# A decoder layer on eight cores: wider diagonal products, an earlier turn of one weight block, more and earlier fillers, one folding step joined to another

**Trace summary.** One profiled execution on the slowest core, in us unless ns is written; L12 is line 12 of the kernel. 1 busy time (PEld: TensorE's weight loads), 2 busy tenths in 40 slices (PEclk: granted clock), 3 DMA queues, 4 the chain that ended last, 5 costly groups with the idle time before them and its releaser, 6 DMA issues.

```text
span 157.9 us, 3618 instructions; the slowest of 8 cores (155.3 to 157.9 us)
## 1 busy us (share of the span) xinstructions
PE 148.4 (94%) x1057; PEld 129.3 (82%) x1057; DVE 104.8 (66%) x278; ACT 93.2 (59%) x265; POOL 23.4 (15%) x36
## 2 busy tenths in 40 slices
PE   3899999699998999999999999999999999999973
PEld 3796566488986888999999999999899999998542
DVE  1306581544797868879778778788697787654532
ACT  0510595266578597487776776876867868745010
POOL 2403364018983000000000000000000000000110
PEclk9999885999999999999999999999999999999999
DMA  3899996100000000000000000000000000000000
GB/s 66 194 409 273 295 272 190 56 0 6 0 0 0 0 4 2 0 4 2 0 4 0 2 0 4 0 0 4 2 0 2 0 4 0 0 4 0 2 0 17
DMA packets 7136, 7.18 MB, mean 45 GB/s; under 512 B 781, under 2 KB 5966, under 8 KB 7118
## 3 DMA queue, kind: packets, MB, share of 16 engines
q1 hardware_dynamic: 7118, 6.96, 15.0%
HBM read 6.89 MB, written 0.07 MB: 44 GB/s over the span
## 4 chain that ended last, share of the span: by engine, by line
PE 85%; DVE 5%; issue 3%; POOL 2%; ACT 2%; DMA 1%; DVEq 0%; POOLq 0%; ACTq 0%
PE ps_zy L558 19%; PE ps_t L548 14%; PE ps_s L535 8%; PE ps_s L539 7%; PE ps_s L536 7%; PE ps_s L558 3%; PE ps_s L396 2%; PE ps_t L428 2%; PE ps_zy L584 2%; PE ps_t L388 2%; POOL rstd L272 2%; PE ps_s L411 2%; PE ps_s L422 2%; PE ps_zy L411 1%; PE ps_zy L515 1%
## 5 line engine op out<-in xcount | busy, mean ns | idle before, releaser
L792 ACT ACTIVATE pt_hi<-ps_t 128x512 fp32r<-128x512 f32 x64 | 33.1, 517 | 26.2 <-PE ps_t L548 25.2
L984 DVE TENSOR_REDUCE mx<-ps_s 128x1 f32<-128x288 f32 (+1 forms) x64 | 35.5, 572 | 13.5 <-PE ps_s L539 13.5
L1012 DVE TENSOR_TENSOR pt_lo<-ps_t,pt_hi 128x512 fp32r<-128x512 f32 x64 | 36.1, 581 | 3.6 <-ACT pt_hi L792 3.6
L781 ACT ACTIVATE probs<-ps_s,ebias 128x512 f32<-128x512 f32 (+1 forms) x64 | 37.7, 594 | 0.3 <-issue 0.3
L548 PE MATMUL ps_t<-ident,probs 128*128 128x128 f32 (+1 forms) x208 | 33.3, 273 | 0.6 <-ACT probs L781 0.4
L548 PEld LDWEIGHTS ps_t<-ident,probs 128*128 128x128 f32 (+1 forms) x208 | 24.8, 140 | 3.8 <-issue 1.3
L558 PE MATMUL ps_zy<-pt_hi,keys_hi 128*128 128x256 f32 (+1 forms) x91 | 26.3, 289 | 0.0
L535 PE MATMUL ps_s<-ctx_hi,qf_hi 128*128 128x288 f32 (+1 forms) x64 | 25.9, 404 | 0.2 <-ACT probs L781 0.2
L558 PE MATMUL ps_zy<-pt_lo,keys_hi 128*128 128x256 f32 (+1 forms) x91 | 26.0, 285 | 0.0
L558 PE MATMUL ps_zy<-pt_hi,keys_lo 128*128 128x256 f32 (+1 forms) x91 | 25.4, 280 | 0.0
L539 PE MATMUL ps_s<-ctx_hi,qf_lo 128*128 128x288 f32 (+1 forms) x64 | 22.1, 346 | 0.0
(11 more groups left out here) (176 smaller groups left out, 206.7 us busy)
## 6 DMA issues: line engine op xcount, KB each, us to landing
ctx_raw<-in_ctx_t SPq DMA_DIRECT2D x1, 800.5 KB, 10.6
keys_raw<-in_ctx_k SPq DMA_DIRECT2D x1, 768.0 KB
w_pq<-in_pq SPq DMA_DIRECT2D x2, 256.0 KB, 5.7
w_pk<-in_pk SPq DMA_DIRECT2D x2, 256.0 KB, 6.2
w_pv<-in_pv SPq DMA_DIRECT2D x1, 512.0 KB, 7.2
w_wq<-in_wq SPq DMA_DIRECT2D x1, 512.0 KB, 8.0
w_po<-in_po SPq DMA_DIRECT2D x1, 512.0 KB, 12.0
w_wk<-in_wk_t SPq DMA_DIRECT2D x1, 512.0 KB, 7.3
```

Source lines behind the costliest of these rows:

```text
L781: act.activation(probs[:, u % 2, CUTS[c]:CUTS[c + 1]], ps_s[:, c, 0:w], ACT.Exp, bias=ebias[:, u:u + 1], scale=TEMP, accum_out=sums[:, u, ...
L792: act.activation(hi, src, ACT.Copy).then_inc(pthi_done, 1)
L984: return dve.tensor_reduce(mx[:, u, c:c + 1], ps_s[:, c, 0:chunk_width(c)], AX.X, ALU.max)
L1012: dve.tensor_tensor(lo, src, hi.bitcast(F32), ALU.subtract).then_inc(ptlo_done, 1)
```

**Starting point.**

| | before |
|---|---|
| time, median of 3 runs | 158.44 us |
| span of the profiled execution, slowest core (5) | 157.9 us |
| spans of the eight cores | 155.3 to 157.9 us |
| PE busy | 148.4 us (94%) |
| PEld busy | 129.3 us (82%) |
| DVE busy | 104.8 us (66%) |
| ACT busy | 93.2 us (59%) |
| POOL busy | 23.4 us (15%) |
| chain that ended last, by engine | PE 85%, DVE 5%, issue 3%, POOL 2%, ACT 2% |

**Computes.**

```python
x = x + attn(layernorm(x))             # 16 heads of 64, causal, see below
x = x + xattn(layernorm(x), context)   # 16 heads of 64 over 1601 context rows
x = x + ffn(layernorm(x))              # 384 hidden columns, int32 weights / 127

# attn: x is (4, 256, 128)
logits = einsum('bhmk,bhnk->bhmn', Q, K) * sqrt(64), masked above the diagonal
key_weights = softmax(logits)
o = einsum('bhmm,bhmv->bhmv', key_weights, V)   # only the DIAGONAL of the weights
y = einsum('bhmv,hdv->bmd', o, P_o)

# xattn: Wq, Wk, Wv are (128, 16*64), Wo is (16*64, 128)
q, k, v = query @ Wq + bq, key @ Wk + bk, value @ Wv + bv
out = softmax(q k^T / 8) v, heads side by side, @ Wo + bo + query
return layernorm(out) * gamma + beta
```

**Patch.** The diagonal products get a stationary window of 128 columns out of `head_win` and add up in one place in PSUM, one column per head. The first block of w_wq is turned behind the second query projection, into `ps_t[0]`, and ScalarE copies it. Fillers multiply a tile of zeros that VectorE writes as its first instruction; there are 37 instead of 26 ahead of the first turn, 4 between the two turns, and 14 instead of 20 behind them. The value weights of pair 7 are folded together with those of pairs 5 and 6.

```diff
@@ -72,10 +72,10 @@
 
 
         ident = sb("ident", [P, P])
-        ident_b = sb("ident_b", [P, P], BF16)
+        ident_b, fill = sb("ident_b", [P, P], BF16), sb("fill", [P, P], BF16)
         mask_b = sb("mask_b", [P, 2, SQ], BF16)
         nhalf = sb("nhalf", [P, 2])
-        head_ones = sb("head_ones", [P, 2])
+        head_win = sb("head_win", [P, P + H])
         bk_heads, bq_heads = sb("bk_heads", [P, NP, 2]), sb("bq_heads", [P, 2])
 
         wq_turned, w_qk, kq_bias = sb("wq_turned", [P, P]), sb("w_qk", [P, 2, P]), sb("kq_bias", [P, 2])
@@ -147,7 +147,7 @@
         diag_mm, gap_done, ediag_done = sem("diag_mm"), sem("gap_done"), sem("ediag_done")
         vs_mm, os_done, ot_mm, ot_cp, ot_cp_dve, ys_mm, x1_done = (sem(n) for n in ("vs_mm", "os_done", "ot_mm", "ot_cp",
                                                                                      "ot_cp_dve", "ys_mm", "x1_done"))
-        fold_last = sem("fold_last")
+        fill_done = sem("fill_done")
         wqt_mm, wqt_cp, wqk_mm, wqk_cp = sem("wqt_mm"), sem("wqt_cp"), sem("wqk_mm"), sem("wqk_cp")
         fold_mm, vo_cp, bo_mm, bo_done = sem("fold_mm"), sem("vo_cp"), sem("bo_mm"), sem("bo_done")
         qc_mm, qc_act, qc_dve = sem("qc_mm"), sem("qc_act"), sem("qc_dve")
@@ -199,8 +199,9 @@
         def chunk_width(c):
             return CUTS[c + 1] - CUTS[c]
 
-        WARM = 26
-        FIRST_WARM = 20
+        WARM = 37
+        BETWEEN = 4
+        FIRST_WARM = 14
         FIRST_ORDER = (2, 0, 1, 3)
         TAIL_WARM = 22
         TG = -(-KT // 4)
@@ -282,9 +283,9 @@
             for t in range(2):
                 inverse_root(t, t)
 
-            then(pool.memset(head_ones[:, :], 0.0))
-            then(pool.memset(head_ones[0:DK, 0:1], 1.0))
-            pool.memset(head_ones[DK:P, 1:2], 1.0).then_inc(ones_done, 1)
+            then(pool.memset(head_win[:, :], 0.0))
+            then(pool.memset(head_win[0:DK, H - 2:H - 1], 1.0))
+            pool.memset(head_win[DK:P, H - 1:H], 1.0).then_inc(ones_done, 1)
             pool.wait_ge(ones_done, 1)
             then(pool.memset(bk_heads[:, :, :], 0.0))
             then(pool.memset(bq_heads[:, :], 0.0))
@@ -343,8 +344,6 @@
 
         @block.tensor
         def _(pe):
-            pe.wait_ge(ident_done, 1)
-
             def fold_values(first, last):
 
                 for p in range(first, last):
@@ -366,12 +365,18 @@
                               stop=True)
 
 
+            def fillers(n):
+
+                for _k in range(n):
+                    pe.matmul(ps_t[1][:, 0:P], fill[:, :], fill[:, :], start=True, stop=True)
+
+            pe.wait_ge(fill_done, 1)
+            fillers(WARM)
+            pe.wait_ge(ident_done, 1)
             pe.wait_ge(identb_done, 1)
-            for _k in range(WARM):
-                pe.matmul(ps_t[1][:, 0:P], ident_b[:, :], ident_b[:, :], start=True, stop=True)
-
-
             for t in range(2):
+                if t:
+                    fillers(BETWEEN)
                 pe.wait_ge(xn0_done, t + 1)
                 pe.transpose(ps_s[:, 3 - t, 0:P], xn0[:, t, :], ident[:, :]).then_inc(xt0_mm, 1)
 
@@ -419,8 +424,8 @@
                 pe.wait_ge(ones_done, 1)
                 pe.wait_ge(prod_done, k + 1)
                 for p in range(k * NP // 2, (k + 1) * NP // 2):
-                    mm = pe.matmul(ps_s[:, 0, 2 * p:2 * p + 2], qk_prod[:, p, :], head_ones[:, :], start=True,
-                                   stop=True)
+                    window = head_win[:, H - 2 - 2 * p:H - 2 - 2 * p + P]
+                    mm = pe.matmul(ps_s[:, 0, 0:P], qk_prod[:, p, :], window, start=(p == 0), stop=(p == NP - 1))
                 mm.then_inc(diag_mm, 1)
 
             def values(n):
@@ -428,8 +433,7 @@
                 pe.matmul(ps_t[n][:, :], xt0[:, 0:P], w_pv[:, n * BANK:(n + 1) * BANK], start=True,
                           stop=True).then_inc(vs_mm, 1)
 
-            for _k in range(FIRST_WARM):
-                pe.matmul(ps_t[1][:, 0:P], ident_b[:, :], ident_b[:, :], start=True, stop=True)
+            fillers(FIRST_WARM)
             pe.wait_ge(xt0_dve, 1)
             self_q(0)
             pe.wait_ge(xt0_act, 1)
@@ -438,6 +442,8 @@
             pe.wait_ge(mask_done, 1)
             logits(0)
             self_q(1)
+            pe.wait_ge(wq_got, 16)
+            pe.transpose(ps_t[0][:, 0:P], w_wq[:, 0:P], ident[:, :]).then_inc(wqt_mm, 1)
             self_k(2)
             self_k(3)
             logits(1)
@@ -446,20 +452,16 @@
             diagonal(0)
             diagonal(1)
             pe.wait_ge(pv_got, 16)
+            pe.wait_ge(wqt_cp, 1)
             values(0)
             values(1)
 
             pe.wait_ge(es_done, 12)
-            pe.wait_ge(wq_got, 16)
-            pe.transpose(ps_s[:, 2, 2 * P:3 * P], w_wq[:, 0:P], ident[:, :]).then_inc(wqt_mm, 1)
-
             pe.matmul(ps_s[:, 3, 0:P], ident[:, :], x_in[:, 0, :], start=True, stop=False)
             pe.wait_ge(po_got, 16)
 
             def turn_self(g):
                 pe.wait_ge(os_done, g + 1)
-                if g == 2:
-                    pe.wait_ge(wqt_cp, 1)
                 for c in range(2 * g, 2 * g + 2):
                     mm = pe.transpose(turned_bank(g)[:, (c % 2) * P:(c % 2 + 1) * P],
                                       o_self[:, c * P:(c + 1) * P], ident[:, :])
@@ -578,7 +580,6 @@
             def project(j):
 
                 pe.wait_ge(z_cp, j + 1)
-                pe.wait_ge(vo_cp, 5)
                 pe.wait_ge(y_added, j + 1)
                 for a in range(2):
                     mm = pe.matmul(ps_y[:, a * P:(a + 1) * P], z_sb[:, j % 2, a, :], w_vo[:, 2 * j + a, :],
@@ -590,7 +591,7 @@
 
             pe.wait_ge(xn_done, 1)
             pe.transpose(ps_t[0][:, 0:P], xn1[:, :], ident[:, :]).then_inc(xt_mm, 1)
-            fold_values(5, NP - 1)
+            fold_values(5, NP)
             pe.wait_ge(xt_cp, 1)
             for a in range(2):
 
@@ -637,15 +638,7 @@
                         pe.wait_ge(qflo_done, 5)
                         bk_share(4, NP, ps_z)
                     turn(u, 2)
-                    if u == 0:
-
-                        for a in range(2):
-                            rows = slice(a * DK, (a + 1) * DK)
-                            pe.matmul(ps_y[:, a * P:(a + 1) * P], w_wv[rows, NP - 1, :], w_wo[rows, NP - 1, :],
-                                      start=True, stop=True).then_inc(fold_last, 1)
-                            pe.wait_ge(fold_last, a + 1)
                     if u == 1:
-                        pe.wait_ge(vo_cp, 5)
                         fold_queries(5)
                     if u == 3:
                         pe.wait_ge(qflo_done, len(QF_PARTS))
@@ -722,6 +715,8 @@
                 act.wait_ge(qs_mm, n + 1)
                 act.activation(qs[:, 4 * n:4 * n + 4, :], ps_t[n][:, :].rearrange("p (c n) -> p c n", n=P),
                                ACT.Copy, scale=SHARP).then_inc(qs_done, 1)
+            act.wait_ge(wqt_mm, 1)
+            act.activation(wq_turned[:, :], ps_t[0][:, 0:P], ACT.Copy).then_inc(wqt_cp, 1)
             for g in range(GROUPS):
                 for i in range(4):
                     if g == GROUPS - 1 and i == 2:
@@ -767,9 +762,9 @@
             act.wait_ge(bias_got, 48)
             for p in range(4):
                 cross_bias(p, ps_s[:, CH - 1, p * P:(p + 1) * P])
-            act.wait_ge(fold_mm, NP - 1)
-            copy_vo(4, NP - 1, 0)
-            copy_vo(4, NP - 1, 1)
+            act.wait_ge(fold_mm, NP)
+            copy_vo(4, NP, 0)
+            copy_vo(4, NP, 1)
             round_queries(2)
 
             def exps(u, c):
@@ -815,10 +810,6 @@
                 round_turned(u, 2)
                 if u + 1 < H:
                     exps(u + 1, 0)
-                if u == 0:
-                    act.wait_ge(fold_last, 2)
-                    act.activation(w_vo[:, H - 2:H, :], ps_y[:, 0:2 * P].rearrange("p (a n) -> p a n", a=2),
-                                   ACT.Copy).then_inc(vo_cp, 1)
                 if u == 1:
                     round_queries(5)
             round_turned(H - 1, 3)
@@ -865,6 +856,7 @@
                                       ALU.mult).then_inc(done, 1)
 
 
+            dve.memset(fill[:, :], 0.0).then_inc(fill_done, 1)
             dve.memset(spare[:, :], 0.0).then_inc(spare_done, 1)
             dve.wait_ge(x_got, 16)
             normalise(0, [x_in[:, t, :] for t in range(2)], [xn0[:, t, :] for t in range(2)], xn0_done)
@@ -925,8 +917,6 @@
                               ps_s[:, 0, 0:H].rearrange("p (g j a) -> p g a j", a=2, j=2),
                               nmx[:, :].rearrange("p (g a j) -> p g a j", a=2, j=2), ALU.add).then_inc(gap_done, 1)
             inverted = invert_sums(first_twelve)
-            dve.wait_ge(wqt_mm, 1)
-            dve.tensor_copy(wq_turned[:, :], ps_s[:, 2, 2 * P:3 * P]).then_inc(wqt_cp, 1)
             weighed = weights(first_twelve, inverted)
             weigh_values(0, weighed)
             weigh_values(1, weighed)
```

**Outcome.** The edit saved 0.93% of the run time.

The changed kernel takes 0.9907 of the time of the kernel before, with a 95% interval of 0.9882 to 0.9933: about 1.5 us less than 158.4 us, where 3.0 us less had been forecast. Over all fifteen comparable runs of each the medians are 157.4 and 158.3 us, only 0.9 us apart.

What follows compares the result with a forecast made beforehand. TensorE was taken to bound the kernel nearly everywhere. For core 5, 1.5 + 0.1 + 1.0 + 0.7 = 3.3 us, less 0.3 for another slowest core, gave 158.44 - 3.0 = 155.4 us, range 153.9 to 157.3.

Steps and rivals of the forecast that it cites:

- The wider diagonal products keep the clock up: Self-attention value products: 128 moving columns hold the clock, 1.5 us off core 5, nothing on cores that never fell.
- The wider products themselves take 0.1 us less, 2.3 us instead of 2.45.: Diagonal products: 2.3 us against 2.45, 0.1 us less, or a little more where the clock was full.
- The gap before the first turn of the self-attention's result loses 1.0 us: Before o_self's first turn: without w_wq's copy, diagonal weights are ready earlier; 1.0 of 1.32 us won on every core.
- Six fillers fewer are 0.7 us, if w_pq has landed.: Fillers behind the turns: six fewer of twenty that took 2.34 us save 0.7 us, provided w_pq has landed.
- Folding pair 7 with the others is net nothing, since ScalarE's exponentials set the next scores.: Pair 7's serial fold of 1.09 us: exponentials set the next scores and its products move earlier, so net nothing.
- Another core may become the slowest, 0.3 us.: Across cores: one that kept its clock gains less and may become slowest; 0.3 us taken off the gain.
- That earlier work meets loads that have not landed: Turn of w_wq's block: if w_wq is late on some core, TensorE loses 4 us, ending near 159.4 us.

Runs made afterwards that it cites:

- two near ones: The changed kernel with ten loop fillers and later keys rounding, plus either two-column diagonal products (ratio 0.9844) or 26 late first fillers (ratio 0.9873).
- one of the near kernels: Two-column diagonal products put back in the changed kernel with ten loop fillers and later keys rounding; ratio 0.9844 to the kernel before.
- the repaired kernel: The changed kernel plus ten fillers in the loop's first pass and the keys rounded after w_vo's copies; 155.4, 155.8 and 157.0 us, ratio 0.9884.

**Why the prediction was wrong by half.**

**The main cause.** The forecast took the fall of TensorE's granted clock for something that one core had and that the wider products would end. The change ended it there and opened two other idle stretches behind which the clock falls, so that falls were as common as before: 43 of 152 cores showed one, after 26 of 96, and in 14 of the 15 comparable runs of the changed kernel the slowest core was one of them. The change makes a core without a fall 1.2 us shorter on average (154.5 us before, 153.3 after); most of the rest of the 3.0 us that were forecast was to come from the clock, and did not.

In one of the two stretches, the first pass of the cross-attention loop, TensorE now stands 1.21 us, where it stood 0.36; in the other it waits, 1.35 us on one core and 1.97 us in a kernel with the same wait, for a ScalarE copy that is queued behind the load of the keys. In the traces the granted clock falls to 0.50 behind each of them on single cores, for about 3 us or more, and cores with a fall had a median span of 155.2 us. At a rate of 43 in 152 all eight cores are spared in 7 of 100 runs (0.72 to the eighth power, an estimate that takes the cores as independent), so the slowest of eight nearly always pays.

With ten fillers in the first stretch, 2 of 30 cores fell; with the keys rounded later as well, 1 of 36. The ten comparable runs of that last kernel and of two near ones had a median of 155.9 us, against 157.4 us for the changed kernel and 158.1 to 158.3 us for the kernel before; 155.4 us had been forecast. Not all of that 1.5 us is the clock's: cores without a fall ended at 152.8 us instead of 153.3, which the later rounding of the keys brings by itself (152.9), and one of the near kernels still had falls on 8 of 48 cores and was no slower. How the 1.5 us divide between the falls and the earlier copies no run separates.

The Trainium skill, in its page TensorE: Matmul & The Clock Gate, Part 1, says that the clock is held at half by default and that activity releases it, judged in a window that runs free of the kernel, so that the same kernel changes its speed at other points in other runs. What the trace shows fits: the same 1.21 us stood on all eight cores of one execution, and the clock fell behind it on one.

Point by point:

- **The wider diagonal products keep the clock up** (1.5 us on the slowest core). Right as a mechanism: the two value products took 1.88 us instead of 3.45, and with the narrow products back in the repaired kernel 8 of 48 cores fell instead of 1 of 36, one of them with 3.66 us for the values. As a term of the time it was mis-sized: with the narrow products the repaired kernel took 0.9844 of the time before, with the wide ones 0.9884, and the intervals overlap. The 1.5 us were read from one execution of the kernel before that was worse than the others on record: four of its cores had a mean clock of 0.982 or less and the slowest took 157.9 us, while of the 96 cores counted in other runs none was below 0.988 and none in a comparable run ended after 156.9 us. Six of its cores also stood at a clock of 0.81 for some microseconds, which the forecast did not count: core 5, for which it added up 3.3 us, was 4.7 us shorter in the execution after.
- **The wider products themselves take 0.1 us less, 2.3 us instead of 2.45.** They took 2.02 us, 0.4 us less on core 5, which had stood at 0.81 there before; against a core at the full clock, which did the narrow ones in 1.92 us, they cost 0.1 us.
- **The gap before the first turn of the self-attention's result loses 1.0 us**, once VectorE's copy is out of the way. Right: 1.32 us became 0.21.
- **Six fillers fewer are 0.7 us, if w_pq has landed.** The condition failed on some cores: one waited 1.11 us for w_pq and began its first projection at 8.72 us, as before. What the fillers brought beside it had not been seen: TensorE was at full speed by then, and the projection took 1.13 us instead of 2.02. The rows for this stood in the trace before, as 117 ns for a filler on that core and 0.145 us for each instruction of a later projection. With the first fillers late again in the repaired kernel, three of eight cores took 1.7 to 2.0 us, and a core without a fall lost 0.3 us on average.
- **Folding pair 7 with the others is net nothing, since ScalarE's exponentials set the next scores.** This is the step that failed. It is right about the work: from the query fold ahead of it to the next scores a core without a fall took 3.35 us before and 3.25 after. But the fold had kept TensorE busy through a wait of other engines. Its removal cost nothing where it stood, and 1.4 us behind it on the core whose clock then fell (7.68 us from these scores to the next head's, against 6.29 on a core without a fall).
- **Another core may become the slowest, 0.3 us.** Far too little. The forecast treated the fall of the clock as something one core had and would lose; in the runs it is a chance that each core has (28% of them showed a fall after the change, 27% before), and two new stretches replaced the one taken away.
- **That earlier work meets loads that have not landed** was named for w_wq alone, as the way to a slower kernel. It cost 0.35 to 0.5 us on two cores. The keys mattered more: ScalarE waited for them on all eight cores, for 0.8 to 2.7 us on six, and TensorE up to 1.35 us behind it.

**What to carry to other kernels.**

Where the time is that of the slowest of eight cores, count on how many cores the clock falls over many runs, not only how long it lasts on one, and look for every stretch in which TensorE stands or does narrow products. Work that can be taken out of a wait is not free to take out: if it kept TensorE busy, put fillers in its place (with ten of them here the short falls went from 39 of 152 cores to none of 30). When a stage is made to end sooner, look at which in-order queue waits for a load right behind it, and move that wait behind the copies that TensorE needs.

**What the runs showed of the hardware.**

- The clock fell to 0.50 with TensorE counted as busy all the time, behind sixteen matmul instructions of two columns (1.92 us; one core traced, with the two repairs), and behind idle time as short as 0.69 + 0.52 us with one instruction of 0.30 us between. The Trainium skill, in TensorE: Matmul & The Clock Gate, under "HAM oscillation", gives as the rule to avoid idle gaps of the engine that are longer than these; here the measurement decides.
- At the start of the kernel the products run at half speed while the granted clock is told as 1.00 (core 5 before, 6.5 to 8.7 us): fillers of 117 ns against 68 ns, a first projection of 2.02 us against 1.13. The durations, not the clock's row, show this state.
- In the trace before, six cores had a granted clock of 0.81 in some stretch between 16 and 33 us, neither of the two levels, and the other two, 0 and 1, stayed at 1.00. In the runs recorded core by core the cores with a mean clock below 0.95 came in pairs, 0 and 1, 2 and 3, 4 and 5 or 6 and 7, in all 26 runs that had any. Two cores of one die, by windows, in the repaired kernel with the narrow products (core 1, then core 2):

```profile
100.00:140.00 40.00, 40.00 (x314) 38.29 (x313) 29.70 (x80) 28.08 (x79) 0.00 (x0) 1.00 0.01 2
100.00:140.00 40.00, 40.00 (x268) 38.30 (x267) 29.72 (x76) 25.19 (x70) 0.00 (x0) 0.81 0.01 2
```

  The Trainium skill, in TensorE: Matmul & The Clock Gate, Part 1, tells of a limiter that takes a whole die to 13/16 once three of its cores run dense products. 13/16 is the 0.81 seen here, but here it took pairs of cores and left the other pair of the die at 1.00, and the measurement decides. Whether the narrow products or the fillers had a part in the short stretch was not tried.
